# Masked key blocks of two attentions written by ScalarE from PSUM, with the mask as scale, in place of two GpSimd operations

## The edit

ScalarE writes `kblk` and `kxblk` itself from the projection's PSUM bank: one activation for each of the two mask columns (and for each half of the width in the context keys), with the column of `kmask` as the scale of each partition. For the context keys the bias has to be masked too, and the first job makes `bk_masked` for that. `kxblk` now holds the blocks of two sequences. `kT`, `kxT` and the GpSimd operations `pool_kblk` and `pool_kxblk` go, and their entries in GpSimd's order. TensorE's scores wait for ScalarE's `taken` signals. The waits that go into the list HELD, which are left out since others cover them, and two waits that now name `taken["k"]` in place of `kblk_made` are cut here.

```diff
@@ -199,8 +200,8 @@
             x1T = sb1("x1T", [P, 2, KC, S])
             qxT = sb1("qxT", [P, KC, S])
             vrow = sb1("vrow", [P, D])
-            kxT = sb1("kxT", [P, 2, KC, 2 * K2])
-            kxblk = sb1("kxblk", [P, KC, RH, K2])
+            bk_masked = sb1("bk_masked", [P, KC, RH])
+            kxblk = sb1("kxblk", [P, 2, KC, RH, K2])
             vX = sb1("vX", [P, 2, CH, KC, 64])
             x2s = sb1("x2s", [P, 2, TPB, D])
@@ -219,7 +220,6 @@
             xkT = sb_early("xkT", [P, 2, KC, NSEG, KEYS])
             wT = sb_early("wT", [P, 3, KC, D])
             qT = sb_early("qT", [P, KC, S])
-            kT = sb_early("kT", [P, KC, NSEG, KEYS])
             kblk = sb_early("kblk", [P, KC, NSEG, RH, KEYS])
             vA = sb_early("vA", [P, NSEG, D])
             xres = sb_early("xres", [P, TPB, D])
@@ -284,8 +284,8 @@
         computed = {j: signal(f"computed_{j}", n) for j, n in JN.items()}
         taken = {j: signal(f"taken_{j}", n) for j, n in JN.items() if j not in ("rk", "tot", "spr", "bo")}
         logits_made = signal("logits_made", TPB)
-        kblk_made = signal("kblk_made", 1)
-        kxblk_made = signal("kxblk_made", 1)
+        kmask_made = signal("kmask_made", 1)
+        bk_ready = signal("bk_ready", 1)
         x1r_made = signal("x1r_made", 1)
         stats_done = {n: signal(f"stats_done{n}", 2) for n in (1, 2)}
         mean_done = {n: signal(f"mean_done{n}", 2) for n in (1, 2)}
@@ -421,19 +421,19 @@
             r_gate_sum0:15 r_place0:15 plan12:1 eps:1 norm:0 r_gate0:15 bias:2
         """
         POOL_FIRST = """
-            kblk0:0 kblk0:1 scale0:0 scale1:0 scale0:1 rstd10:0 rstd11:0 kxblk0:0 kblk0:2 scale1:1 scale2:0
-            scale3:0 x1r0:0 scale4:0 rstd10:1 rstd11:1 scale5:0 kxblk0:1 scale0:2 scale1:2 rstd20:0
+            scale0:0 scale1:0 scale0:1 rstd10:0 rstd11:0 scale1:1 scale2:0
+            scale3:0 x1r0:0 scale4:0 rstd10:1 rstd11:1 scale5:0 scale0:2 scale1:2 rstd20:0
         """
         POOL_ORDER = """
-            scale2@3 r_count0@5 x1r0@3 scale3@3 kblk0@1 rstd10@2 rstd11@2 scale4@3 r_count_tile1@5 scale5@3
-            kxblk0@2 scale0@1 r_count_tile2@5 r_count_tile3@5 rstd21@4 rstd20@3 scale1@1 x1r0@2 kblk0@0 rstd21@3
-            scale2@2 scale3@2 scale4@2 rstd10@1 rstd11@1 enter0@5 scale5@2 scale0@0 r_less_max0@3 kxblk0@1
+            scale2@3 r_count0@5 x1r0@3 scale3@3 rstd10@2 rstd11@2 scale4@3 r_count_tile1@5 scale5@3
+            scale0@1 r_count_tile2@5 r_count_tile3@5 rstd21@4 rstd20@3 scale1@1 x1r0@2 rstd21@3
+            scale2@2 scale3@2 scale4@2 rstd10@1 rstd11@1 enter0@5 scale5@2 scale0@0 r_less_max0@3
             scale1@0 rstd20@2
         """
         POOL_LAST = """
-            x1r0:13 rstd21:12 scale2:13 kblk0:15 r_count0:11 scale3:13 scale4:13 scale5:13 rstd10:14 rstd11:14
-            r_count_tile1:11 kxblk0:14 r_count_tile2:11 r_count_tile3:11 scale0:15 scale1:15 clear0:0 rstd20:13
-            scale2:14 scale3:14 x1r0:14 rstd10:15 rstd11:15 rstd21:13 kxblk0:15 scale4:14 scale5:14 enter0:11
+            x1r0:13 rstd21:12 scale2:13 r_count0:11 scale3:13 scale4:13 scale5:13 rstd10:14 rstd11:14
+            r_count_tile1:11 r_count_tile2:11 r_count_tile3:11 scale0:15 scale1:15 clear0:0 rstd20:13
+            scale2:14 scale3:14 x1r0:14 rstd10:15 rstd11:15 rstd21:13 scale4:14 scale5:14 enter0:11
             scale2:15 r_count0:13 scale3:15 r_count_tile1:13 rstd20:14 r_less_max0:13 r_count_tile2:13
             r_count_tile3:13 scale4:15 scale5:15 gather:0 x1r0:15 gather:1 rstd21:14 gather:2 gather:3
             r_count0:15 rstd20:15 rstd21:15 gather:4 gather:5 gather:6 r_less_max0:15 r_count_tile1:15
@@ -754,7 +754,7 @@
                 wait(pe, taken["q" if kind == "a" else "qx"], b, held="pe_scores.2", part=n)
             if kind == "a":
                 if k == 0:
-                    wait(pe, kblk_made, b, held="pe_scores.3", part=n)
+                    wait(pe, taken["k"], b, held="pe_scores.3", part=n)
                 for h in range(KC):
                     for r in range(RT):
                         rows = slice(r * RROWS, (r + 1) * RROWS)
@@ -763,12 +763,12 @@
                                                 kblk[rows, h, k].rearrange("p h k -> p (h k)"), start=True, stop=True)
             else:
                 if k == 0:
-                    wait(pe, kxblk_made, b, held="pe_scores.4", part=n)
+                    wait(pe, taken["kx"], b // 2, held="pe_scores.4", part=n)
                 t, h = k // 2, k % 2
                 for r in range(RT):
                     rows = slice(r * RROWS, (r + 1) * RROWS)
                     last = nc.tensor.matmul(ps_s[:, r, 0:RH * K2], qxT[rows, h, t * P:(t + 1) * P],
-                                            kxblk[rows, h].rearrange("p h k -> p (h k)"),
+                                            kxblk[rows, b % 2, h].rearrange("p h k -> p (h k)"),
                                             start=True, stop=True)
             last.then_inc(sc_done[kind].sem, 1)
@@ -1034,8 +1034,14 @@
                 wait(act, sc_done["a"], b - 1, held="act_take.2", part=job)
                 last = nc.scalar.copy(qT[:].rearrange("p c n -> p (c n)"), src)
             elif job == "k":
-                wait(act, kblk_made, b - 1, held="act_take.3", part=job)
-                last = nc.scalar.copy(kT[:].rearrange("p c s k -> p (c s k)"), src[:, 0:256])
+                wait(act, sc_done["a"], b - 1, held="act_take.3", part=job)
+                if b == 0:
+                    act.wait_ge(kmask_made.sem, 1)
+                for o in range(RH):
+                    last = nc.scalar.activation(
+                        kblk[:, :, :, o, :].rearrange("p c s k -> p (c s) k"),
+                        src[:, 0:KC * NSEG * KEYS].rearrange("p (n k) -> p n k", k=KEYS), ACT.Copy,
+                        scale=kmask[:, o:o + 1])
             elif job == "v":
                 wait(act, pv_done["a"], b - 1, held="act_take.4", part=job)
                 if b == 0:
@@ -1053,12 +1059,18 @@
                     wait(act, vx_placed[(b - 1) % 2], (b - 1) // 2, held="act_take.6", part=job)
                 last = nc.scalar.copy(vrow[0:K2, :], src[0:K2, 0:D])
             elif job == "kx":
-                wait(act, kxblk_made, b - 3, held="act_take.7", part=job)
+                wait(act, sc_done["x"], b - 1, held="act_take.7", part=job)
                 if b == 0:
                     act.wait_ge(w_loaded["small"].sem, w_loaded["small"].at(0))
+                    for c in range(KC):
+                        last = nc.scalar.activation(bk_masked[:, c, :], kmask[:], ACT.Copy, scale=bk_s[:, c:c + 1])
+                    last.then_inc(bk_ready.sem, 1)
+                    act.wait_ge(bk_ready.sem, 1)
                 for c in range(KC):
-                    last = nc.scalar.activation(kxT[:, b // 2 % 2, c, :], src[:, c * S:c * S + 2 * K2], ACT.Identity,
-                                                bias=bk_s[:, c:c + 1])
+                    for o in range(RH):
+                        last = nc.scalar.activation(
+                            kxblk[:, :, c, o, :], src[:, c * S:c * S + 2 * K2].rearrange("p (n k) -> p n k", n=2),
+                            ACT.Identity, bias=bk_masked[:, c, o:o + 1], scale=kmask[:, o:o + 1])
             elif job == "qx":
                 wait(act, sc_done["x"], b - 1, held="act_take.8", part=job)
                 if b == 0:
@@ -1504,17 +1516,6 @@
             nc.gpsimd.tensor_tensor(p, p, rden[:, par, 0:heads, None].to_broadcast([P, heads, width]),
                                     ALU.mult).then_inc(scaled[kind].sem, 1)
 
-        def pool_kxblk(pool, b):
-
-            if not exists(b):
-                return
-            wait(pool, taken["kx"], b // 2, held="pool_kxblk.1")
-            wait(pool, sc_done["x"], b - 1, held="pool_kxblk.2")
-            for h in range(KC):
-                last = nc.gpsimd.tensor_tensor(kxblk[:, h], kxT[:, b // 2 % 2, h, None, b % 2 * K2:(b % 2 + 1) * K2].to_broadcast([P, RH, K2]),
-                                               kmask[:, :, None].to_broadcast([P, RH, K2]), ALU.mult)
-            last.then_inc(kxblk_made.sem, 1)
-
         def pool_x1r(pool, b):
 
             if not exists(b):
@@ -1526,28 +1527,12 @@
             nc.gpsimd.tensor_tensor(x1r[:, :, 0:D], x1[:], bo_s[:, None, :].to_broadcast([P, TPB, D]),
                                     ALU.add).then_inc(x1r_made.sem, 1)
 
-        def pool_kblk(pool, b):
-
-            if not exists(b):
-                return
-            wait(pool, taken["k"], b, held="pool_kblk.1")
-            wait(pool, sc_done["a"], b - 1, held="pool_kblk.2")
-            for h in range(KC):
-                last = nc.gpsimd.tensor_tensor(
-                    kblk[:, h], kT[:, h, :, None, :].to_broadcast([P, NSEG, RH, KEYS]),
-                    kmask[:, None, :, None].to_broadcast([P, NSEG, RH, KEYS]), ALU.mult)
-            last.then_inc(kblk_made.sem, 1)
-
         def pool_routing(pool):
```

(16 more changed lines are left out.)

## The program it belongs to

```python
x = layernorm(x + attn(x, W_qkv, W_out))              # softmax(q k^T / 4) v, by segments, 64 keys each
x = layernorm(x + xattn(x, ctx, Wq, bq, Wk, bk, ...)) # 77 keys; k = ctx Wk^T + bk
x = layernorm(x + moe(x, router_w, w1, b1, w2, b2))   # top-1 of 14 experts, weighted
```

## Baseline

| what | value |
|---|---|
| median of 3 runs | 591.0 us (590.06 to 591.56) |
| the profiled execution's own time | 590.49 us |
| its span | 588.8 us |
| TensorE matmuls | 561.0 us busy, 95% |
| TensorE weight loads | 474.9 us, 81% |
| VectorE | 467.0 us, 79% |
| ScalarE | 342.0 us, 58% |
| GpSimd | 411.0 us, 70% |
| GpSimd L1504, scaling of prob, x96 | 138.2 us |
| share of the chain that ended last | PE 50%, POOL 19%, issue 16%, DVE 6% |

### Its profile

One profiled execution on the slowest core, in us unless ns is written; L12 is line 12 of the kernel. 1 busy time (PEld: TensorE's weight loads), 2 busy tenths in 40 slices (PEclk: granted clock), 3 DMA queues, 4 the chain that ended last, 5 costly groups with the idle time before them and its releaser, 6 DMA issues.

```text
span 588.8 us, 16683 instructions
## 1 busy us (share of the span) xinstructions
PE 561.0 (95%) x5608; PEld 474.9 (81%) x5608; DVE 467.0 (79%) x1071; ACT 342.0 (58%) x842; POOL 411.0 (70%) x555
## 2 busy tenths in 40 slices
PE   7989999999999999999999999979999999999994
PEld 5867788787788788788778778758989999998993
DVE  3778999999999999999999989864556556556574
ACT  2456666666676665666667566545645555554551
POOL 4446675677777677778768766766687778678685
PEclk9899999999999999999999999968999999999998
DMA  7472233334135135134333322104334323334220
GB/s 220 147 262 78 57 87 92 89 83 123 45 93 159 42 87 154 37 79 122 87 86 104 103 60 62 31 12 112 87 83 108 83 77 91 81 88 112 63 56 2
DMA packets 78852, 53.65 MB, mean 91 GB/s; under 512 B 39206, under 2 KB 71338, under 8 KB 78768
## 3 DMA queue, kind: packets, MB, share of 16 engines
q1 hardware_dynamic: 73424, 43.90, 28.2%
q0 software_dynamic: 5344, 8.67, 5.1%
HBM read 40.55 MB, written 14.13 MB: 93 GB/s over the span
## 4 chain that ended last, share of the span: by engine, by line
PE 50%; POOL 19%; issue 16%; DVE 6%; DMA 3%; POOLq 2%; ACT 2%; SPq 1%; DVEq 0%; ACTq 0%
PE ps_r L830 14%; PE ps_r L748 11%; PE ps_s L770 4%; PE ps_r L910 4%; PE ps_r L815 4%; POOL out L1617 4%; POOL rs L1625 4%; POOL token_lists L1587 4%; POOL prob L1504 4%; POOL xg L1611 3%; DMA slots<-token_lists 3%; PE ps_s L761 2%; PE ps_r L803 2%; PE ps_r L887 2%; PE ps_r L912 2%
## 5 line engine op out<-in xcount | busy, mean ns | idle before, releaser
L1504 POOL TENSOR_TENSOR prob<-prob,rden 128x616 f32<-128x616 f32 (+1 forms) x96 | 138.2, 1448 | 54.7 <-DVE rden L1178 54.0
L1007 ACT COPY probT<-ps_r 128x512 f32<-128x512 f32 x192 | 86.7, 479 | 48.3 <-PE ps_r L748 46.9
L1146 DVE TENSOR_REDUCE mx<-ps_s 128x8 f32<-128x616 f32 (+1 forms) x96 | 88.8, 925 | 19.6 <-PE ps_s L761 12.8
L1027 ACT ACTIVATE prob<-prob 128x616 f32<-128x616 f32 (+1 forms) x96 | 79.5, 833 | 33.2 <-DVE prob L1157 33.1
L748 PE MATMUL ps_r<-ident,prob 128*128 128x128 f32 (+1 forms) x576 | 89.6, 284 | 4.6 <-POOL prob L1504 3.9
L1166 DVE TENSOR_REDUCE den<-prob 128x8 f32<-128x616 f32 (+1 forms) x96 | 88.5, 922 | 6.9 <-ACT prob L1027 5.6
L1157 DVE TENSOR_TENSOR prob<-ps_s,mx 128x616 f32<-128x616 f32 (+1 forms) x96 | 89.8, 935 | 4.5 <-PE ps_r L748 3.0
L964 PEld LDWEIGHTS ps_s<-xgT,w1b 128*128 128x128 f32 x720 | 87.2, 192 | 2.4 <-issue 0.3
L964 PE MATMUL ps_s<-xgT,w1b 128*128 128x128 f32 x720 | 87.9, 275 | 0.2 <-ACT xgT L1112 0.2
L980 PE MATMUL ps_r<-w2s,hT 128*128 x360 | 85.4, 381 | 1.3 <-DVE yb L1407 1.1
L748 PEld LDWEIGHTS ps_r<-ident,prob 128*128 128x128 f32 (+1 forms) x576 | 67.0, 144 | 20.3 <-issue 13.2
(11 more groups left out here) (159 smaller groups left out, 1010.5 us busy)
## 6 DMA issues: line engine op xcount, KB each, us to landing
w1s<-in_w SPq DMA_DIRECT2D x28, 256.0 KB
w2s<-in_w SPq DMA_DIRECT2D x28, 256.0 KB
b2r<-in_b SPq DMA_DIRECT2D x45, 128.0 KB, 3.3
xT<-in_x_cols SPq DMA_DIRECT2D x16, 256.0 KB, 3.0
xres<-in_x SPq DMA_DIRECT2D x16, 256.0 KB, 3.0
x_rows<-x2s SPq DMA_DIRECT2D x32, 128.0 KB, 2.8
token_lists<-w1s SPq DMA_DIRECT2D x3, 1024.0 KB, 5.2
xkT<-in_xk_cols SPq DMA_DIRECT2D x16, 128.0 KB, 2.7
```

The source lines that it names most:

```text
L1007: nc.scalar.copy(probT[0:rows, par, first:last], src[0:rows, 0:last - first]).then_inc(pT_copied[kind].sem, 1)
L1027: nc.scalar.activation(prob[:, n % 3, 0:width], prob[:, n % 3, 0:width], ACT.Exp, scale=SCALE).then_inc(exp_done[kind].sem, 1)
L1146: nc.vector.tensor_reduce(m, s, axis=AX, op=ALU.max).then_inc(max_done[kind].sem, 1)
L1504: nc.gpsimd.tensor_tensor(p, p, rden[:, par, 0:heads, None].to_broadcast([P, heads, width]), ALU.mult).then_inc(scaled[kind].sem, 1)
```

## Forecast, written ahead of the run

TensorE was taken to bound the loop over the sequences. From 591.0 us, less 0.4 for the fill, plus 3 kept of the stalls, came 593.6 us; it predicted 593.5 us, range 588.5 to 597.0.

## Measured

Slower: a run takes 1.4% more time than it did.

| | before | after |
|---|---|---|
| median of 10 runs | 588.4 us (585.65 to 591.97) | 597.0 us (593.79 to 601.14) |
| ratio of the times | | 1.0135, 95% interval 1.0102 to 1.0169 |
| the profiled execution's own time | 590.49 us | 593.12 us |
| its span | 588.8 us | 591.2 us |

The ratio, times 588.4, gives 7.9 us more (6.0 to 9.9); the two medians lie 8.6 us apart. Of the 25 runs of the kernel before that were taken beside the experiments one was slow, 639.93 us at a granted clock of 0.841, and is left out of all comparisons; the other 24 took 586.50 to 592.37 us. The three runs known ahead of the prediction (591.0 us) lay in the upper half of what the kernel before does.

The account below looks back on a forecast made before the run.

Parts of the forecast that it names:

- GpSimd's 33.7 us: Loop over the sequences: 33.7 us taken off GpSimd lie nearly all in its slack, since TensorE would not start transposes sooner.
- The doubled key writes: Key job on ScalarE: two copies for one, about 0.4 us more each time, absorbed by 0.93 us of ScalarE idle time.
- The fill: Pipeline fill: first score matmul waits 0.80 us for kblk; ScalarE's second write takes back about 0.4, so 0.4 won once.
- The context key job stalls TensorE: Loop, ahead of the attend matmuls: TensorE stands 0.65 us more in each of about 7 two-sequence iterations, 4.5 us.
- The first job: First context key job on ScalarE: also makes the masked bias, with a wait, about 1 us, partly on the fill's path.
- Part of these stalls should be given back: Chain through VectorE and GpSimd, which now has room: part of the TensorE stalls returns, leaving 3 us.
- The strongest way to the faster side: Loop: GpSimd's scaling hands prob over 0.8 to 1.2 us sooner per iteration, kernel ends at 586.5 us; chance of faster 0.2.

## Looking back

### Why the prediction had the right sign and a third of the size

The main cause: the context key job on ScalarE went from 0.67 to 1.59 us, directly ahead of a short copy that TensorE's next matmuls need, and TensorE, busy for 49.2 of 50 us in the loop, lost 0.70 us in each pass of two sequences. With that half alone undone the kernel took 588.7 us, ratio 0.9987 to before; with the other half alone undone it took 596.2 us, as slow as with the whole change (597.0). With the short copy ahead of the job and nothing else moved, the loop's passes were back at 47.15 us from 47.85, as in the kernel before, and the kernel took 593.0 us.

- **TensorE bounds the loop, so GpSimd's 33.7 us are worth nothing there.** Right. GpSimd's busy time fell by 29.8 us, and its idle time ahead of the scaling of prob, spent waiting for VectorE, rose by 29.6. With the copy moved ahead GpSimd has all that room, and a pass takes the 47.15 us of the kernel before, no less.
- **The doubled key writes are absorbed.** Right in the loop. They took 0.84 us in place of 0.37 in each of 16 sequences, and with them alone the kernel was as fast as before (0.9987, interval 0.9951 to 1.0023). At the first context key job, with the whole change, one of them stands directly ahead in the queue and lengthens that stop: with the key half undone the first pass lost 0.9 us in place of 1.4.
- **The fill wins 0.4 us.** Right for the first scores: TensorE waited 0.38 us for them in place of 0.80. The first context key projection came 1.7 us sooner; the other 1.3 go with a granted clock of 1.00 in place of 0.66 from 15 to 20 us. In all three traces in which ScalarE writes the key blocks the clock is 1.00 there, in the three in which GpSimd does 0.66 to 0.70, so this too may come of the change; it wasn't settled.
- **The context key job stalls TensorE 0.65 us in each of about seven passes, 4.5 us.** Right to a tenth of a microsecond in each pass, but by luck, since two errors cancel. The four operations were priced like the old ones, 1.35 us in all; they took 1.59, since a scale by partition beside the bias makes each 91 ns longer. And the slack was taken as none where it was 0.22 us. The slack is worked out from two kernels: a job 0.92 us longer cost 0.70 us a pass, and one 0.60 us longer (the kernel before with `kxT` written in six pieces) cost 0.38. Measured: 0.68 to 0.71 us in six passes, 4.2 us.
- **The first job costs about 1 us.** 1.4 us were measured there, where the transposes waited 1.59 us for the PSUM bank. The last job, outside the loop, cost 0.9 us, also more than a pass.
- **"Part of these stalls should be given back where the chain runs through VectorE and GpSimd, which now has room; I keep 3 us."** This step failed, and it is the largest part of the miss: 2.5 us, where the change was put 5.3 us too low in all (2.6 against 7.9). The rest of the miss is 1.2 us by which the stalls were priced too low and 1.6 us that the traces don't show. The stalls priced came to 5.5 us; the trace holds 6.7 us from the first context key projection to the last scores, and nothing was given back there: every pass was late by what its stall added, up to +4.95 us at the last scores. GpSimd's part of the chain is 19% before and after, and its operations there did not get shorter: the scaling of prob took 1448 and 1449 ns on average, a write of the token lists 1015 ns in both.
- The strongest way to the faster side, scaling that no longer queues behind the spreading operations, so that TensorE's 0.8 us of idle time in 50 us goes, didn't come: this idle time stayed with the copy moved ahead, and GpSimd's scaling waits for VectorE.

The forecast was 2.5 us more than the 591.0 us known then, with 593.5 us as the likeliest time; the medians are 588.4 and 597.0 us, at the upper edge of the range (588.5 to 597.0). That the time still lies inside is luck too: the three runs known then were 2.6 us above the later median, and the same forecast from 588.4 us would have ended its range at 594.4. About 6.7 us of some 7.9 are read in the traces as TensorE's delay in the attentions, less 0.4 won at the start. The 1.6 us beyond (2.9, if the quicker stretch at the start belongs to the change) are not explained. The interval of the difference is 6.0 to 9.9 us, and runs of like granted clock differ by 6.8 to 7.2 us. More time at the 1.2 GHz level doesn't show: the mean granted clock is 0.985 over the 12 runs after and 0.984 over 24 of the kernel before.

### What to carry to other kernels

An engine that is 60% busy isn't free: what a longer job costs is decided by what stands behind it in its own queue and by whom that is awaited, less the slack there (0.22 us here), once for each time it happens. Moving work from a slack engine to a less busy one gains nothing while a third bounds both, and a stall on the bounding engine should be counted in full, not as half given back, unless a row shows where it would be absorbed. If the work must move, put the awaited short operation ahead of it in the order: done in the loop alone, that won back 4 of about 8 us (593.0 against 597.0).

### What the runs showed of the hardware

- An activation from PSUM of 128x154 float32 took 389 ns with a bias by partition and 480 ns with bias and scale; a copy of 128x256 took 371 ns and the same with a scale by partition 472 ns. In a row the activations start 0.11 us before the one ahead has ended.
- Cutting the same columns into three times as many activations made the job 1.27 in place of 0.67 us, 0.15 us for each of the four further ones.
- The same kernel's runs spread over 6 us (585.65 to 591.97), and the mean granted clock of a run moves with it: the runs of the kernel before beside the experiments had 0.993 at 586.5 us and 0.980 at 592.4 us. A single profiled span, here 588.8 against 591.2 us, can hide most of an 8 us difference; at like clock (0.992 and 0.993) the two kernels' runs lie 6.8 us apart.
